# A mixture-of-experts block on one core: expert numbers loaded fifteen at a time, and four places in the last pass

### What does this kernel compute?

```python
h = _layernorm(x) * (1 + ca) + sa
x = x + ga * gather_conv(h)                     # 16 sequences of 512 tokens, 128 channels
h = _layernorm(x) * (1 + cb) + sb
scores = einsum('btd,ed->bte', h, gate_w)       # 8 experts
topk_scores, topk_idx = top_k(scores, 2)
topk_probs = softmax(topk_scores)
h12 = einsum('btd,ehd->bteh', h, w12)           # 2 x 256 hidden per expert
hidden = silu(h12[..., :256]) * h12[..., 256:]
expert_out = einsum('bteh,edh->bted', hidden, w3)
y = sum(total_probs[..., None] * expert_out)    # only two experts per token have a weight
x = x + gb * y
```

### What was edited?

TensorE's loads from the table of expert numbers take 15 numbers each (into one half of 30 registers) where they took 4 (into one half of 8). SyncE's own loads of the tiles' addresses stay at four. In the last pass, the fetched rows have four places: two where they were, two in the space of the first-layer expert weights; the sums have four places: two where they were, two in a ring that the passes before have used. Four blocks are fetched ahead of the first store, and the fetch of block f+4 stands behind the store of block f.

```diff
+REGS = 15
+FRING = 4
...
-        y1 = att[:, 0:4, :]...
-        y2 = att[:, 4:8, :]...
+        y12 = [att[:, 0:8, :]....rearrange("p (k s n) -> p k s n", k=2, s=2),
+               flat.rearrange("p (k s n) -> p k s n", k=2, s=2)]
...
-        xf = ka[:, :, :, :].rearrange("p s h k -> p s (h k)")
+        xf = [ka[:, n, :, :].rearrange("p h k -> p (h k)") for n in range(2)]
+        xf += [ee[:, 2 * n:2 * n + 2, :].rearrange("p a n -> p (a n)") for n in range(2)]
...
-            fetch(0, 0)
-            fetch(1, 1)
+            for f in range(FRING):
+                fetch(f)
             for f in range(PAIRS):
                 store(f)
-                if f + 2 < PAIRS:
-                    fetch(f + 2, f % 2)
+                if f + FRING < PAIRS:
+                    fetch(f + FRING)
...
-            experts = [None] * 8
+            experts = [None] * (2 * REGS)
...
             for j in range(-2, SLOT_TILES + 1):
-                if (j + 2) % 4 == 0 and j + 2 < SLOT_TILES:
-                    n = (j + 2) % 8
-                    experts[n:n + 4] = nc.values_load_multi_w_load_instructions(whichi[0:1, j + 2:j + 6], engines=(mybir.EngineType.PE,),
-                                                                                min_val=0, max_val=EXPERTS - 1)[1]
+                if (j + 2) % REGS == 0 and j + 2 < SLOT_TILES:
+                    n = (j + 2) % (2 * REGS)
+                    experts[n:n + REGS] = nc.values_load_multi_w_load_instructions(whichi[0:1, j + 2:j + 2 + REGS], engines=(mybir.EngineType.PE,),
+                                                                                   min_val=0, max_val=EXPERTS - 1)[1]
...
-                link(nc.vector.tensor_tensor(xf[:, s, :], y1[:, s, :], y2[:, s, :], ALU.add))
...
-                nc.vector.tensor_tensor(xf[:, s, :], xf[:, s, :], xm[f], ALU.add).then_inc(s_o, 1)
+                s = f % FRING
+                both12, o = y12[s // 2][:, :, s % 2, :], xf[s]
...
+                if f >= FRING:
+                    dve.wait_ge(s_out[s], 16 * (f // FRING))
+                link(nc.vector.tensor_tensor(o, both12[:, 0, :], both12[:, 1, :], ALU.add))
+                link(nc.vector.tensor_tensor(by_token, by_token, rows(gbm[:, f, :], [[0, RES], [1, C]]), ALU.mult))
+                nc.vector.tensor_tensor(o, o, xm[f], ALU.add).then_inc(s_o, 1)
```

More of the change, by code:

```diff
@@ L237, in build @@
         idu = sb("idu", [P, XRING], u32)
-        y1 = att[:, 0:4, :].rearrange("p a n -> p (a n)").rearrange("p (s n) -> p s n", s=2)
-        y2 = att[:, 4:8, :].rearrange("p a n -> p (a n)").rearrange("p (s n) -> p s n", s=2)
+        y12 = [att[:, 0:8, :].rearrange("p a n -> p (a n)").rearrange("p (k s n) -> p k s n", k=2, s=2),
+               flat.rearrange("p (k s n) -> p k s n", k=2, s=2)]
         xm = [xc[:, 0, :], xc[:, 1, :], xc[:, 2, :]] + [ht[:, n, :, :].rearrange("p r t -> p (r t)") for n in range(2)]
@@ L281, in build @@
         s_ys = [sem(f"expert_scattered{n}") for n in range(YRING)]
-        s_xf = [sem(f"pair_fetched{n}") for n in range(2)]
+        s_xf = [sem(f"pair_fetched{n}") for n in range(FRING)]
         s_xm = sem("kept_rows_loaded")
         s_sum, s_o = sem("sums_ready"), sem("out_ready")
-        s_out = [sem(f"out_stored{n}") for n in range(2)]
+        s_out = [sem(f"out_stored{n}") for n in range(FRING)]
         def spread_over(src, n):
@@ L466, in kept_in, with fetch @@
                     sp.dma_start(xm[f], xscr[f, :, :]).then_inc(s_xm, 16)
-            def fetch(f, s):
-                for k, dst in enumerate((y1, y2)):
+            def fetch(f):
+                s = f % FRING
+                for k in range(TOP):
                     o = (k * PAIRS + f) * RES * P
-                    sp.dma_start(dst[:, s, :], yscr[o:o + RES * P, :].rearrange("(p r) c -> p (r c)", r=RES)).then_inc(s_xf[s], 16)
+                    sp.dma_start(y12[s // 2][:, k, s % 2, :], yscr[o:o + RES * P, :].rearrange("(p r) c -> p (r c)", r=RES)).then_inc(s_xf[s], 16)
             def store(f):
                 sp.wait_ge(s_o, f + 1)
-                sp.dma_start(oflat[f, :, :], xf[:, f % 2, :]).then_inc(s_out[f % 2], 16)
+                sp.dma_start(oflat[f, :, :], xf[f % FRING]).then_inc(s_out[f % FRING], 16)
             sp.wait_ge(s_tab, 1)
@@ L485, in _ @@
                 sp.wait_ge(s_ys[n], 16 * len(range(n, SLOT_TILES, YRING)))
-            fetch(0, 0)
-            fetch(1, 1)
+            for f in range(FRING):
+                fetch(f)
             for f in range(PAIRS):
                 store(f)
-                if f + 2 < PAIRS:
-                    fetch(f + 2, f % 2)
-            for n in range(2):
-                sp.wait_ge(s_out[n], 16 * PAIRS // 2)
+                if f + FRING < PAIRS:
+                    fetch(f + FRING)
+            for n in range(FRING):
+                sp.wait_ge(s_out[n], 16 * len(range(n, PAIRS, FRING)))
         @block.gpsimd
@@ L1141, in hidden @@
                     pe.wait_ge(s_hid, j - 1)
-                nc.tensor.matmul(ps_h[j % 2][:, :], xT[:, j % 2, :], w12[:, bass.ds(experts[j % 8] * (2 * FF), 2 * FF)], start=True, stop=True).then_inc(s_hp, 1)
+                nc.tensor.matmul(ps_h[j % 2][:, :], xT[:, j % 2, :], w12[:, bass.ds(experts[j % (2 * REGS)] * (2 * FF), 2 * FF)], start=True, stop=True).then_inc(s_hp, 1)
             def hidden_turned(j):
@@ L1156, in second @@
                 for k in range(HALVES):
-                    last = nc.tensor.matmul(ps_z[j % 2][:, 0:C], hidT[:, j % 2, k * P:k * P + P], w3[:, bass.ds(experts[j % 8] * (HALVES * C) + k * C, C)],
+                    last = nc.tensor.matmul(ps_z[j % 2][:, 0:C], hidT[:, j % 2, k * P:k * P + P], w3[:, bass.ds(experts[j % (2 * REGS)] * (HALVES * C) + k * C, C)],
                                             start=(k == 0), stop=(k == HALVES - 1))
                 last.then_inc(s_zp, 1)
-            experts = [None] * 8
+            experts = [None] * (2 * REGS)
             pe.wait_ge(s_tab, 1)
@@ L1473, in _ @@
             for f in range(PAIRS):
[L1474 to L1477, removed]
-                link(nc.vector.tensor_tensor(xf[:, s, :], y1[:, s, :], y2[:, s, :], ALU.add))
-                link(nc.vector.tensor_tensor(xf[:, s, :].rearrange("p (r c) -> p r c", c=C), xf[:, s, :].rearrange("p (r c) -> p r c", c=C),
-                                             rows(gbm[:, f, :], [[0, RES], [1, C]]), ALU.mult))
-                nc.vector.tensor_tensor(xf[:, s, :], xf[:, s, :], xm[f], ALU.add).then_inc(s_o, 1)
+                s = f % FRING
+                both12, o = y12[s // 2][:, :, s % 2, :], xf[s]
+                by_token = o.rearrange("p (r c) -> p r c", c=C)
+                dve.wait_ge(s_xf[s], 32 * (f // FRING + 1))
+                if f >= FRING:
[3 more added lines that the diff above has]
+                nc.vector.tensor_tensor(o, o, xm[f], ALU.add).then_inc(s_o, 1)
 def kernel(**inputs):
```

### What does the profiler show before the change?

One profiled execution on the slowest core, in us unless ns is written; L12 is line 12 of the kernel. 1 busy time (PEld: TensorE's weight loads), 2 busy tenths in 40 slices (PEclk: granted clock), 3 DMA queues, 4 the chain that ended last, 5 costly groups with the idle time before them and its releaser, 6 DMA issues.

```text
span 1353.3 us, 34973 instructions
## 1 busy us (share of the span) xinstructions
PE 1144.9 (85%) x11339; PEld 780.8 (58%) x11339; DVE 1039.9 (77%) x2316; ACT 932.5 (69%) x1906; POOL 706.2 (52%) x903
## 2 busy tenths in 40 slices
PE   2699989998998999899899989999941999999940
PEld 1366666666666666666566666666630565655530
DVE  4599899999999999999999999999942333333336
ACT  1488888888888888888888888888810555555530
POOL 3454157358466735846683584545346445554530
PEclk6699999999999999999999999999975999999985
DMA  6545445545555544554555455454522352222237
GB/s 212 154 122 161 120 136 146 149 121 158 147 147 145 148 148 121 159 141 146 148 150 145 123 145 138 146 138 130 166 66 59 109 162 74 68 73 70 72 115 281
DMA packets 213344, 181.27 MB, mean 134 GB/s; under 512 B 147632, under 2 KB 183344, under 8 KB 212272
## 3 DMA queue, kind: packets, MB, share of 16 engines
q1 hardware_dynamic: 204496, 161.12, 42.1%
q0 software_dynamic: 8672, 17.92, 3.9%
HBM read 96.86 MB, written 82.12 MB: 132 GB/s over the span
## 4 chain that ended last, share of the span: by engine, by line
PE 50%; DVE 10%; issue 8%; POOL 7%; ACT 4%; DMA 2%; SPq 0%; DVEq 0%; POOLq 0%; ACTq 0%
PE ps L998 10%; PE ps L1142 8%; PE ps L1018 6%; PE ps L985 5%; DVE aw L1304 5%; PE ps L990 4%; PE ps L1157 4%; PE ps L1005 2%; PE ps L1149 2%; PE ps L1040 2%; PE ps L1028 2%; PE ps L949 2%; DMA att<-y_scratch 2%; POOL slot_scratch L576 1%; PE ps L1136 1%
## 5 line engine op out<-in xcount | busy, mean ns | idle before, releaser
L782 ACT ACTIVATE ee<-ps,f 128x512 f32<-128x512 f32 x512 | 354.2, 692 | 116.0 <-PE ps L985 111.7
L1304 DVE TENSOR_TENSOR aw<-dq,ks 128x520 f32<-128x520 int32 x512 | 417.9, 816 | 0.0
L1294 DVE SCALAR_TENSOR_TENSOR dq<-ps,ee 128x512 int32<-128x512 f32 x512 | 350.3, 684 | 41.3 <-PE ps L990 37.6
L998 PE MATMUL ps<-ident,aw 128*128 128x128 f32 x2048 | 314.7, 277 | 35.7 <-ACT att L790 21.1
L998 PEld LDWEIGHTS ps<-ident,aw 128*128 128x128 f32 x2048 | 239.4, 141 | 178.9 <-DVE aw L1304 64.5
L790 ACT ACTIVATE att<-ps 128x512 f32<-128x512 f32 x512 | 310.1, 606 | 19.0 <-PE ps L998 17.5
L607 POOL COPY kn<-kn 128x256 f32<-128x256 f32 x64 | 25.4, 397 | 342.9 <-DVE kn L1284 337.9
L990 PE MATMUL ps<-cn,ptt 128*128 128x512 bf16 x512 | 195.5, 382 | 9.6 <-DVE dq L1294 9.1
L985 PE MATMUL ps<-cp,ptt 128*128 128x512 bf16 x512 | 197.4, 386 | 0.0
L710 POOL DMA_INDIRECT y_scratch<-aw,idu x135 | 129.2, 957 | 129.4 <-ACT aw L873 128.2
L576 POOL DMA_INDIRECT slot_scratch<-hrow,spotu x128 | 141.2, 1103 | 46.3 <-issue 33.4
(11 more groups left out here) (174 smaller groups left out, 1690.2 us busy)
## 6 DMA issues: line engine op xcount, KB each, us to landing
k_scratch<-kn SPq DMA_DIRECT2D x64, 512.0 KB, 3.2
ka<-e_scratch SPq DMA_DIRECT2D x64, 512.0 KB
ks<-k_scratch SPq DMA_DIRECT2D x128, 130.0 KB
e_scratch<-kr SPq DMA_DIRECT2D x128, 126.0 KB, 3.5
dl<-slot_scratch SPq DMA_DIRECT2D x135, 65.0 KB, 1.8
att<-y_scratch SPq DMA_DIRECT2D x16, 512.0 KB, 5.0
xc<-in_x SPq DMA_DIRECT2D x8, 512.0 KB, 5.9
h_scratch<-hx SPq DMA_DIRECT2D x16, 256.0 KB, 4.0
```

The lines of the kernel that those rows point to most:

```text
L782: act.activation(ee[:, T % ERING, :], ps_p[T % 2][:, :], ACT.Relu, scale=f27[:, i % 2, r, h:h + 1]).then_inc(s_e, 1)
L998: last = nc.tensor.transpose(bank[:, j * P:j * P + P], aw[:, T % RING, o:o + P], ident[:, :])
L1294: nc.vector.scalar_tensor_tensor(dq[:, T % DRING, o:o + 512], ps_n[T % 2][:, :], SCALE, ee[:, T % ERING, :], ALU.mult, ALU.add).then_inc(s ...
L1304: nc.vector.tensor_tensor(aw[:, T % RING, :].rearrange("p (g k) -> p g k", k=8), dq[:, T % DRING, :].rearrange("p (g k) -> p g k", k=8), r ...
```

### How long did it take before?

| | before |
|---|---|
| median of 3 runs | 1357.15 us (1356.79 to 1357.21) |
| profiled execution: time, span | 1355.12 us, 1353.3 us |
| TensorE busy (matmul) | 1144.9 us, 85% |
| VectorE busy | 1039.9 us, 77% |
| ScalarE busy | 932.5 us, 69% |
| GpSimd busy | 706.2 us, 52% |
| chain that ended last | PE 50%, VectorE 10%, issue 8%, GpSimd 7%, ScalarE 4%, DMA 2% |
| DMA | 181.27 MB, mean 134 GB/s |

### What happened to the run time?

The edit cost 1.9% of the run time.

| | before | after |
|---|---|---|
| median | 1356.97 us (1355.66 to 1357.74, 8 runs) | 1382.73 us (1380.77 to 1384.24, 8 runs) |
| ratio, 95% interval | | 1.0191 (1.018 to 1.0202) |
| span of the profiled execution | 1353.3 us | 1380.9 us |
| expert pass, first turn of slots to start of last scatter | 1043.56 to 1304.74, 261.2 us | 1043.91 to 1340.88, 297.0 us |
| start of last scatter to the end | 48.6 us | 40.0 us |

The kernel became 25.8 us slower. The two parts of the change pull apart in the trace: the expert pass grew by 35.8 us, the last pass shrank by 8.5 us.

A forecast was written before the change was run, and what follows sets the result against it. TensorE was taken to bound the expert pass, VectorE and transfers together the last pass. From 1357.15 us, 21 us for fewer loads and 6.5 us for fewer waits were subtracted, giving 1329.6 us, between 1322 and 1347.

The forecast's parts named there:

- TensorE sets the pace of the expert pass: Expert pass: an ordinary tile takes 1.63 us on TensorE, also the distance between neighbouring tiles that load nothing.
- its register loads lie bare on that path: Expert pass: TensorE waits for its own issue at each load; 33 loads, 36.3 us, become 8.
- a load is mostly a fixed cost: Expert-pass loads: some 0.07 us per further number, 8 x 1.9 = 15 us left, 21 us saved.
- a cost by the number would leave almost the same total: Expert-pass loads: if cost goes by the number, 30 to 36 us are left and almost nothing goes.
- 1.10 us for four: Expert pass: cost of one load of four, 2.42 + 1.94 - 2 x 1.63; 0.27 us per number.
- The strongest way to the slower side: Expert-pass loads: over 0.27 us per number, draining TensorE, 8 x 6 = 48 us, total 1362 us; slower 0.03.
- four places take away the waits for fetched rows: Last pass: VectorE waits 8 us for fetched rows; four pairs in flight save 6.5 us of it.
- 356 GB/s: Last pass: taken as the full transfer rate, so all 12.6 MB take 35 us, last store 3.1 us.

### Why was the prediction wrong?

The prediction said 1329.6 us (1322 to 1347) and the kernel took 1382.73 us, 25.8 us more than before. Point by point:

**That TensorE sets the pace of the expert pass, and that its register loads lie bare on that path**, was right. Ordinary tiles stood 1.63 us apart before and after, and what the loads cost came out in the total: with loads of four numbers and the new last pass the kernel took 1346.76 us, with loads of fifteen 1382.73 us.

**That a load is mostly a fixed cost, with 0.07 us for each further number, 1.9 us for fifteen,** was the step that failed. Eight loads of fifteen cost about 70 us (the 34 us of 33 loads of four, at 1.02 us each by most of their distances, and the 36.0 us measured on top), 8.7 us each. Main cause: the range checks. The trace has two sequencer instructions per number to check its range, thirty behind a load of fifteen (x15 and x15 at line 1172). Without them the same kernel took 1342.5 us, 40.2 us less, and 4.3 us less than with loads of four that keep theirs. They hold TensorE for (40.7 - 5.9) / 8 = 4.35 us a load, 0.145 us each, worked out from the total idle times at the loads with and without them, on a table of numbers whose loads all begin at a multiple of 64 bytes; in the changed kernel's trace the thirty of its first load run from 1072.2 to 1076.4 us, 4.2 us. The diff shows the `min_val` and `max_val` that ask for them; the prediction never counted them. The change did not add checks (33 x 8 = 264 before, 8 x 30 = 240 after): it put thirty in a row where there had been eight.

**The second cause** is where a load starts. With fifteen numbers, six of the eight loads began at a byte that is no multiple of 16 from the table's start, and stood 2.1 us longer. With the table spaced so that every load begins at a multiple of 64 bytes, all eight idle times were 5.0 to 5.3 us and the kernel took 1373.2 us, 9.5 us less, checks included. With neither checks nor such starts it took 1321.67 us, and each load cost 1.1 us: for the load proper, the prediction's 1.9 us was not too low but too high. So the 53.3 us that TensorE stood idle at the eight loads of the changed kernel were 34.8 us of checks, 12.6 us of such starts and 5.9 us for the rest of the loads.

The place of the start is what the times follow: of the eight loads, the load instruction itself took 3.57 to 3.96 us at those that did not begin at a multiple of 16 bytes, with and without checks, and 1.57 to 1.72 us at those that did. How many groups of 16 bytes a load reaches over does not explain it: counted from the table's start, the third and seventh load (bytes 180 and 420) reach over four of them, as the fourth and eighth do (bytes 240 and 480), and stood 7.30 and 7.12 us against 5.02 and 5.23, which is as long as the spaced ones stood.

**The third cause** is the clock. During a stall of 7 us all engines ran dry, and TensorE came back at 0.50 of its clock: the tile behind the load took 3.38 us. With neither checks nor such starts the stalls were 0.7 us, the clock kept 1.00, and that tile took about 1.85 us. TensorE's matmuls of the expert pass were busy for 329.4 us in the changed kernel and for 312.9 us in the one with neither; these 16.5 us and the 53.3 us of idle time are the 70 us that the eight loads cost. After stalls of 5.0 to 7.3 us the clock was 0.50 each time; after stalls of 2 to 3 us (loads of eight, and loads of fifteen without checks) it fell at most loads but not at every one, and what decides that is not shown.

**That a cost by the number would leave almost the same total** (30 to 36 us) was also wrong, in the way it was priced. 1.10 us for four was divided by four; but part of a load runs while TensorE still works on queued matmuls: about 1.0 us passes from the start of the load instruction to the end of the last of them, at two numbers (1148.5 to 1149.56 us of that kernel) as at fifteen (1068.5 to 1069.51 us of the changed one). By the price above, the 264 checks of 33 loads of four would take 264 x 0.145 = 38 us if nothing hid them (an estimate), more than the 34 us that those loads cost in all. TensorE's idle times, checks included, were 0.27 us for two numbers, 0.65 for four, 2.06 for eight and 5.1 for fifteen at a good start: each further number cost 0.19, 0.35 and 0.43 us. That fits a hidden part that comes once per load, so that 33 short loads hide more of the checks than 8 long ones; what loads of four cost without checks was not measured, since no run left the checks out at four numbers. Nor do shorter loads win without end: with two numbers per load the kernel took 1356.5 us, 9.7 us more than with four, since each load keeps a part of 0.65 us.

**The strongest way to the slower side** was named (a load that drains TensorE, 1362 us) but got a chance of 3 in 100 and 6 us per load; it took 8.7. No row had priced any count but four, so a factor of four on that term had to be left open.

**In the last pass** the mechanism (four places take away the waits for fetched rows) was right and the size a little low: four places alone gave 9.9 us (8.5 us between the two traces), where 6.5 were counted. VectorE has no wait left after its first. The prediction took 356 GB/s, the rate of one short stretch with fetches alone, for the full rate, and so expected the transfers to bind; with fetches and stores under way together, 397 and 420 GB/s were moved. The four places do not raise the rate of fetches alone: from 1345 to 1348 us of the changed kernel, before the first store, it was 348 GB/s.

### What carries over to other kernels?

A register load is a sequence of instructions: list what the program puts between the load and the next matmul, range checks above all, before deciding how many numbers to load at once. A price seen at one count leaves out the part that queued work hides, so here it scaled neither per number nor per load; time a second count. Once the values were known to be in range and each group started at a multiple of 64 bytes, 8 loads of fifteen without checks took 9 us where 33 loads of four with checks took 34. Loads of four without checks were not timed, so it is not shown that long loads win once the checks are gone.

### What did the runs show of the hardware?

- One of the two instructions of a range check cost 0.145 us of TensorE's time where nothing hid it (34.8 us of idle time for 240 of them). In the trace the pairs of one load begin 0.29 us apart on average (15 from 1072.2 to 1076.2 us).
- Without checks, a load of fifteen numbers that began at a multiple of 16 bytes from the table's start kept TensorE idle for 0.7 to 0.9 us, one that did not for 2.8 to 3.1 us; the load instruction took 1.57 to 1.72 us and 3.57 to 3.96 us (1.86 to 1.93 us at the very first load, ahead of the slots). With loads of two, every other one of which starts 8 bytes off such a multiple, no such step was seen (idle 0.25 to 0.43 us, load instruction 0.53 to 0.56 us, for all). Why the long ones stand longer was not tried, nor which multiple is needed beyond that 16 was enough and 8 was not (with checks, the loads of fifteen at bytes 120 and 360 stood 7.21 and 7.13 us).
- The load instruction's median was 0.54 us for two numbers and, at a good start, 0.33 for four, 0.59 for eight and 1.58 for fifteen. Between four and fifteen that is (1.58 - 0.33) / 11 = 0.11 us for each further number. The idle times give the same, (5.1 - 0.65) / 11 - 0.29 = 0.11 us; this second figure is an estimate: it takes the checks at 0.145 us and the hidden part of a load as the same at both counts.
- Idle times of 2.0 to 2.2 us at the loads of eight were followed at once by a tile at a granted clock of 0.50 (3.33 to 3.51 us) at eight of sixteen loads; at seven the clock fell later, and at one it stayed at 1.00. At loads of fifteen without checks, idle times of 2.8 to 3.1 us slowed the clock at four loads and left it at 1.00 at two (granted clock from 1218.6 to 1222.0 and from 1246.4 to 1250.0 us of that kernel). Idle times of 0.7 to 0.8 us left it at 1.00 at all eight loads (fifteen numbers on the spaced table without checks, from 1051 to 1281 us).
- The same 16 DMA engines moved 356 GB/s in a stretch of fetches (348 in the changed kernel) and 420 GB/s in one of fetches and stores, with a busy share of 1.00 and 1.03.
